# Penalties moved behind a split, last weight loads moved into the first pair, first weights split in the opening: a four-layer residual kernel on one core

## The chip, the core and the metric

The kernel runs on one core of a Trainium2 chip. A core has TensorE for matrix products, VectorE and ScalarE for element-wise work, GpSimd for a little of that, and SyncE, which here only issues DMA transfers. Each engine takes its instructions in order; semaphores tie the engines to each other. The metric is the device time of one execution in microseconds, the lower the better: the median of 3 runs was 900.04 us (898.43 to 900.05).

## The reference

The input x holds 32 sequences of 128 tokens with 512 features, in float32. Four layers follow each other, each added to its input. Per sequence there is a type (0 to 2), a profile (0 to 6), three stencil factors and an expert (0 to 7).

```python
# L0: attention with one score per token and a mask by type (prefix, postfix, all but itself)
attn_in = tanh(einsum('bsd,da->bsa', hidden, W1) + b1)
scores  = einsum('bsa,a->bs', attn_in, v)
p       = softmax(where(mask, scores[:, None, :], NEG_INF)); pooled = p @ hidden / cnt
# L1: adapter chosen by profile, then a layer norm
z = relu(hidden @ down_w[id] + bd);  y = hidden + z @ up_w[id] + bu;  layernorm(y) * g + b
# L2: reaction and diffusion
zX * lap_x(y) + zY * lap_y(y) + zR * y * (1 - y)
# L3: MLP 512 -> 2048 -> 384 shared columns + 128 columns of the sequence's own expert
h = gelu(x @ W1 + b1);  concat(h @ W2 + b2, h @ We[expert] + be)
x = x + L0(x); x = x + L1(x); x = x + L2(x); x = x + L3(x)
```

## The kernel before

The 32 sequences are worked on as 16 pairs. The opening brings pair 0 through layers 0 to 2. Then `step(p, front)` runs for p = 0 to 15: it computes the inner layer (layer 3) of pair p and, in between, layers 0 to 2 ("the front") of pair p + 1. A step has 16 slots t, one for each block of 128 hidden features. TensorE makes in slot t the twelve products of `mlp_in(p, t)` (L920), then a piece of the next pair's front, then the six products of `mlp_out(p, t - 1)` (L937).

To be precise enough, each float32 operand is split into a rounded part (`_hi`) and a rest (`_lo`), and a product is made as three: hi x hi, hi x lo, lo x hi. For a hidden block this is `hidden(p, t)`: ScalarE applies GELU (L484, and L482 for h_hi from block 4 on), VectorE makes h_hi in blocks 0 to 3 (L714) and h_lo in all (L716). `mlp_out` waits for h_lo. For the weights it is ScalarE's `split_weights_hi(w)` (L469 to L471) and VectorE's `split_w1_lo(w)` (L673) and `split_w2_lo(w)` (L678), once for each of the 16 blocks. Blocks 0 to 2 are split around the end of the opening, the rest in the slots of step 0. From then on only the expert columns are split anew (L475, L683).

The weights arrive in eight groups of two blocks (`load_weights(g, es)`): the w1 part (L269), the shared w2 part (L270) and two expert parts (L277), all counted on the semaphore `w_in[g]`, 64 when all four are there. SP issues all these loads; `index` (L218) reads an index into a register, 11 times in all. In the opening SP issues groups 0 to 7 in order, mixed with the loads of the front, and only then the loads of step 0.

The penalties (`penalties(s)`, L725 and L731) are six VectorE instructions that write the masks of the next pair into `prob`; `scores(s)` (L737), in slot 1, adds the scores to them. At a step's start VectorE does in order: `add_residual(p - 1)` (L705), `penalties(p + 1)`, `hidden(p, 0)`.

In the opening ScalarE copies u, the projected x, for both sequences (L509), then the softmax weights (L514). VectorE's `soft(0)` (L751) and `base(0, j)` (L761) stand before and behind the products with these weights. `project` (L952) is the product with the down weights `dw_sb`; for the second sequence of pair 1 it stands in slot 5 of step 0. The order of all this is written out by hand; no scheduler moves it.

Of the kernel before, what the change touches and what calls it, by code (L numbers as in the profile page):

```python
# [34 lines left out]
HI_FROM = 4  # L35

LOAD_EXPERTS, SPLIT_EXPERTS = 3, 6

MANY = 112
MASK_OPS, LAP_OPS = 8, 12  # L40
# [18 lines left out]
def build(nc, x, xT, pt, prof, zXYR, expert, l0_w1, cols_src, dw, db, uw, ub, lng, lnb,  # L59
          w1, w2, b2, we, be, out):  # L60
    with ExitStack() as ctx:
# [154 lines left out]
        def _(sp):  # L216
# [7 lines left out]
            def load_x(s):  # L224
                sp.dma_start(xt[:, :, :], x[bass.ds(2 * s, 2)].rearrange("j p n -> p j n")).then_inc(x_in, 16)
# [37 lines left out]
                for j in range(2):  # L263
                    sp.dma_start(be_sb[:, j, :], every(be, es[j])).then_inc(be_in, 16)

            def load_weights(g, es):

                two, rows_ = slice(2 * g, 2 * g + 2), slice(2 * g * P, 2 * (g + 1) * P)
                sp.dma_start(w1_raw[:, :, rows_], w1[:, rows_].rearrange("(c p) n -> p c n", p=P)).then_inc(w_in[g], 16)  # L269
                sp.dma_start(w2e_raw[:, two, EX:EX + SH],  # L270
                             w2[rows_, :].rearrange("(h p) n -> p h n", p=P)).then_inc(w_in[g], 16)
                for j in range(2):
                    load_expert(g, j, es[j], w_in[g])

# [36 lines left out]
            def opening():  # L311
                for h in range(2):
                    half_c, half_rows = slice(h * DC // 2, (h + 1) * DC // 2), slice(h * D // 2, (h + 1) * D // 2)
                    sp.dma_start(l0_w1_raw[:, half_c, :], l0_w1[half_rows, :].rearrange("(c p) n -> p c n", p=P)).then_inc(hid_in[h], 16)
                    sp.dma_start(xT_v[:, half_c, :], xT[half_rows, 0:TOK].rearrange("(c p) n -> p c n", p=P)).then_inc(hid_in[h], 16)
                load_x(0)
                sp.wait_ge(idx_in, 32)
                e = [index(0, k) for k in range(3)]
                es = [index(1, j) for j in range(2)]
                load_down(e[0], 0, 0)  # L320
                load_down(e[1], 1, 1)
                load_norm_bias(e[0], 0, 0)
                load_up(e[0], 0, 0)
                load_norm_bias(e[1], 1, 1)
                load_up(e[1], 1, 1)
                load_up_bias(e[0], 0, 0)
                load_up_bias(e[1], 1, 1)
                load_gain(e[0], 0, 0)
                load_gain(e[1], 1, 1)
                load_weights(0, es)  # L330
                load_weights(1, es)
                sp.wait_ge(u_done, 2)
                load_down(e[2], 0, 2)
                load_xT(1)
                load_weights(2, es)
                sp.wait_ge(base_made, 1)
                load_norm_bias(e[2], 0, 2)
                sp.wait_ge(up_done, 1)
                load_up(e[2], 0, 2)
                sp.wait_ge(y_made, 1)  # L340
                load_up_bias(e[2], 0, 2)
                load_weights(3, es)
                sp.wait_ge(scaled_made, 1)
                load_gain(e[2], 0, 2)
                load_expert_bias(es, 0)
                load_weights(4, es)
                sp.wait_ge(lap_done, 2)
                load_x_after(1)
                sp.dma_start(b2_sb[:, :], b2.rearrange("a n -> (a n)").partition_broadcast(P)).then_inc(b2_in, 16)
                load_weights(5, es)  # L350

                sp.wait_ge(scaled_made, 2)
                sp.wait_ge(y_made, 2)
                sp.wait_ge(base_made, 2)
                load_weights(6, es)
                load_weights(7, es)

            def step(p, front):

# [9 lines left out]
                for t in range(HC):  # L369
                    if t == 1 and not first:  # L370
                        store(p - 1)
                    if experts_at(t, LOAD_EXPERTS):
                        ahead, c = experts_at(t, LOAD_EXPERTS)
                        if (ahead and front) or not (ahead or first):
                            load_experts(p + ahead, c, es_next if ahead else es)
                    if front and t == 4:
                        load_expert_bias(es_next, s)
                    if front:
                        load_front(t, s, 1, e1, 0)
                    if more:  # L380
                        load_front(t, s + 1, 0, e2, 1)
                    if more and t == LOADS["xT"]:
                        load_xT(s + 1)
                    for j in range(2 if front else 0):
                        if t == LOADS["shift"][j]:
                            shift_rows(s, j)
                    if more and t == LOADS["x"]:
                        load_x_after(s + 1)
# [76 lines left out]

        @block.scalar
        def _(act):
            def split_weights_hi(w):
                act.wait_ge(w_in[w // 2], 64)  # L469
                act.copy(w1_hi[:, :, w * P:(w + 1) * P], w1_raw[:, :, w * P:(w + 1) * P]).then_inc(w1_hi_made, 1)  # L470
                act.copy(w2e_hi[:, w, :], w2e_raw[:, w, :]).then_inc(w2_hi_made, 1)  # L471

            def split_experts_hi(p, c):
                act.wait_ge(w_in[c], 64 + 32 * p)
# [77 lines left out]
            def opening():  # L552
# [9 lines left out]
                act.wait_ge(cols_in, 16)  # L562
                attention_in(0)
                exponentials(0)
                for j in range(2):
                    copy_u(0, j, u_of[j])
                for j in range(2):
                    copy_weights(0, j, at_of[j])
                for j in range(2):
                    act.wait_ge(zT_done, j + 1)  # L570
                    act.wait_ge(dw_in[j], 32)
                    act.activation(th_of(j), zT_of[j], ACT.Relu, bias=db_sb[:, j:j + 1]).then_inc(z_made, 1)
                act.wait_ge(tab, TAB_OPS)
                for j in range(2):
                    reaction(0, j)
                split_weights_hi(0)
                for j in range(2):
                    split_turned(0, j)
                split_weights_hi(1)
                split_weights_hi(2)  # L580

            def step(p, front):
                s = p + 1
# [45 lines left out]
        def _(dve):  # L629
# [189 lines left out]
            def opening():  # L819
# [3 lines left out]
                scores(0)  # L823
                setup_stencil()
                soft(0)
                for j in range(2):
                    base(0, j)
                for j in range(2):
# [3 lines left out]
                for j in range(2):  # L832
# [2 lines left out]
                    dve.wait_ge(lap_done, j + 1)  # L835
                    dve.scalar_tensor_tensor(x3[:, j, :], acc[j][:, :], zy[:, j:j + 1], x3[:, j, :],
                                             ALU.mult, ALU.add).then_inc(x3_made, 1)
                split_w1_lo(0)
                for j in range(2):
                    split_turned(0, j)  # L840
                split_w2_lo(0)
                split_w1_lo(1)
                split_w2_lo(1)

            def step(p, front):
# [3 lines left out]
                for t in range(HC):  # L849
                    if t == 0 and not first:  # L850
                        add_residual(p - 1)
                    if first and t == SPLIT_L0_AT:
                        dve.wait_ge(l0_hi_made, 1)
                        dve.wait_ge(hid_done, 2)
                        dve.tensor_tensor(l0_w1_lo[:, :, :], l0_w1_raw[:, :, :], l0_w1_hi[:, :, :].bitcast(F32),
                                          ALU.subtract).then_inc(l0_lo_made, 1)
                    if front and t == 0:
                        penalties(s)
                    hidden(p, t)
                    if front and t == 1:  # L860
                        scores(s)
                    if front and t == 2:
# [259 lines left out]
```

## Time and profile before

| What | Value |
|---|---|
| median of 3 runs | 900.04 us |
| the profiled execution | 901.16 us, span 899.1 us |
| TensorE matmuls busy | 873.3 us (97%) |
| TensorE weight loads busy | 779.7 us (87%) |
| VectorE busy | 632.6 us (70%) |
| ScalarE busy | 469.0 us (52%) |
| GpSimd busy | 106.4 us (12%) |
| mean granted TensorE clock | 0.989 |
| from 34 to 100 us (about step 0) | VectorE busy 54.91 of 66.00 us |

The profile is of one execution. Its own time is 901.16 us; its span, from the first to the last instruction, is 899.1 us. Busy time of TensorE comes in two kinds of rows: PE for the matmuls, PEld for the loads of their stationary operand, which overlap the matmuls. Matmuls are pipelined and their ends are modelled, so a row can reach past the start of the next. A row of the list in order of time gives its start, its length, the engine and line, what is written from what, and in brackets how long the engine was idle before it and what ended that. SPq is SyncE's queue of transfers.

### The profile page before, as it was taken

What the parts mean: (1) busy time and instruction counts of PE and PEld (TensorE: products, weight loads), DVE (VectorE), ACT (ScalarE), POOL (GpSimd) and SP (SyncE); (2) the same over time, 40 slices, a digit from 0 to 9 for tenths busy, and PEclk for the clock granted to TensorE, in tenths of its full rate; (3) what the DMA queues carried; (4) which work ended last, traced back from release to release, by engine and by line L of the source; (5) the groups of instructions that cost most, each with busy time, mean ns of one, the idle gap of its engine ahead of it and who ended that gap; (6) DMA issues with size and microseconds to landing.
All of it is one profiled execution on the core that took longest, in us unless ns stands there. A gap on an engine that the chain in (4) does not pass through costs nothing.

```text
span 899.1 us, 18850 instructions
## 1 busy us (share of the span) xinstructions
PE 873.3 (97%) x5496; PEld 779.7 (87%) x5496; DVE 632.6 (70%) x1329; ACT 469.0 (52%) x1008; POOL 106.4 (12%) x144
## 2 busy tenths in 40 slices
PE   5788999999999999999999999999999999999998
PEld 3577899989999998898999989999898999989897
DVE  5869968677675867868577776867768587776721
ACT  1567554546455555545646454554545555554432
POOL 1111100111101111100111110011100111110010
PEclk9699999999999999999999999999999999999999
DMA  7975245463644536344453634536354453733300
GB/s 229 346 224 174 82 137 163 114 184 99 164 139 123 152 109 196 104 142 139 131 163 111 174 118 130 168 110 186 101 154 146 125 142 114 195 103 108 107 4 24
DMA packets 150543, 126.65 MB, mean 141 GB/s; under 512 B 17336, under 2 KB 118328, under 8 KB 150524
## 3 DMA queue, kind: packets, MB, share of 16 engines
q1 hardware_dynamic: 150088, 126.35, 47.8%
q8 instruction: 8, 0.13, 0.1%
q10 hardware_dynamic: 436, 0.08, 0.0%
q14 instruction: 11, 0.09, 0.0%
HBM read 102.26 MB, written 8.39 MB: 123 GB/s over the span
## 4 chain that ended last, share of the span: by engine, by line
PE 90%; SPq 5%; DVE 2%; issue 2%; DMA 1%; ACT 0%; ACTq 0%; POOL 0%; DVEq 0%
PE h_ps L920 39%; PE acc L937 38%; PE turn L952 3%; PE sc L1030 2%; SPq L277 1%; SPq L270 1%; PE turn L977 1%; PE wide L969 1%; PE turn L969 1%; PE wide L977 1%; PE wide L981 1%; PE turn L979 1%; PE wide L979 1%; PE turn L981 1%; PE sc L963 1%
## 5 line engine op out<-in xcount | busy, mean ns | idle before, releaser
L482 ACT ACTIVATE h_hi<-h_ps,cols 128x256 fp32r<-128x256 f32 x192 | 91.4, 476 | 297.1 <-PE h_ps L920 297.1
L716 DVE TENSOR_TENSOR h_lo<-h_ps,h_hi 128x256 fp32r<-128x256 f32 x256 | 108.1, 422 | 182.3 <-ACT h_ps L484 180.1
L937 PE MATMUL acc<-w2e_hi,h_hi 128*128 128x512 f32 x512 | 211.8, 414 | 2.0 <-DVE h_lo L716 0.2
L937 PE MATMUL acc<-w2e_lo,h_hi 128*128 128x512 f32 x512 | 201.7, 394 | 0.0
L937 PE MATMUL acc<-w2e_hi,h_lo 128*128 128x512 f32 x512 | 200.8, 392 | 0.0
L920 PEld LDWEIGHTS h_ps<-x3T_hi,w_hi 128*128 128x128 f32 x1024 | 156.1, 190 | 27.2 <-DVE w_lo L673 7.0
L920 PE MATMUL h_ps<-x3T_hi,w_hi 128*128 128x256 f32 x1024 | 165.1, 284 | 4.9 <-DVE w_lo L673 4.1
L920 PE MATMUL h_ps<-x3T_lo,w_hi 128*128 128x256 f32 x1024 | 164.9, 283 | 0.0
L920 PE MATMUL h_ps<-x3T_hi,w_lo 128*128 128x256 f32 x1024 | 164.8, 283 | 0.0
L484 ACT ACTIVATE h_ps<-h_ps,cols 128x256 f32<-128x256 f32 x256 | 114.8, 448 | 60.8 <-PE h_ps L920 54.4
L920 PEld LDWEIGHTS h_ps<-x3T_lo,w_hi 128*128 128x128 f32 x1024 | 141.6, 192 | 0.0
L920 PEld LDWEIGHTS h_ps<-x3T_hi,w_lo 128*128 128x128 f32 x1024 | 141.5, 192 | 0.0
L937 PEld LDWEIGHTS acc<-w2e_hi,h_hi 128*128 128x128 f32 x512 | 97.0, 189 | 21.9 <-issue 8.1
L937 PEld LDWEIGHTS acc<-w2e_hi,h_lo 128*128 128x128 f32 x512 | 96.4, 188 | 22.1
L683 DVE TENSOR_TENSOR w2e_lo<-w2e_raw,w2e_hi 128x512 fp32r<-128x512 f32 x120 | 106.0, 884 | 6.5 <-ACT w2e_hi L475 6.4
L937 PEld LDWEIGHTS acc<-w2e_lo,h_hi 128*128 128x128 f32 x512 | 97.3, 190 | 12.4
L475 ACT CAST w2e_hi<-w2e_raw 128x512 fp32r<-128x512 f32 x120 | 74.5, 621 | 0.0
L442 POOL TENSOR_TENSOR res<-x,b_sb 128x384 f32<-128x384 f32 x32 | 33.4, 1044 | 324.4 <-DMA out_x<-res 306.4
L428 POOL TENSOR_TENSOR rstd<-vpe,half 128x1 f32<-128x1 f32 x32 | 18.3, 573 | 339.7 <-DVE vpe L775 339.7
L688 DVE TENSOR_TENSOR scratch<-xt,scratch 128x512 fp32r<-128x512 f32 x30 | 30.2, 1006 | 22.6 <-ACT scratch L503 22.6
L432 POOL TENSOR_TENSOR ya<-xt 128x510 f32<-128x510 f32 x32 | 33.2, 1037 | 84.9 <-DVE xt L785 84.9
L952 PE MATMUL turn<-dw_sb,xT_raw 128*128 128x128 f32 x248 | 33.8, 280 | 2.0 <-DMA db_sb<-in_db 2.0
(144 smaller groups left out, 1012.8 us busy)
## 6 DMA issues: line engine op xcount, KB each, us to landing
w2e_raw<-in_we SPq DMA_DIRECT2D x256, 128.0 KB, 2.2
scratch<-xt SPq DMA_DIRECT2D x60, 224.0 KB, 3.4
xt<-in_x SPq DMA_DIRECT2D x16, 512.0 KB, 3.6
out_x<-res SPq DMA_DIRECT2D x32, 256.0 KB, 2.1
dw_sb<-in_dw SPq DMA_DIRECT2D x31, 256.0 KB, 2.8
lnb_sb<-in_lnb SPq DMA_DIRECT2D x31, 256.0 KB, 4.2
uw_sb<-in_uw SPq DMA_DIRECT2D x31, 256.0 KB, 4.6
ub_sb<-in_ub SPq DMA_DIRECT2D x31, 256.0 KB, 3.8
```

What stands on the lines that cost most here:

```text
L428: pool.tensor_tensor(rstd[:, j:j + 1], vpe[:, j:j + 1], half[:, :], ALU.pow).then_inc(rstd_made, 1)
L432: pool.tensor_tensor(ya[:, j, 1:D - 1], xt[:, j, 0:D - 2], xt[:, j, 2:D], ALU.add).then_inc(nb_made, 1)
L442: pool.tensor_tensor(res[:, j, 0:SH], x3[:, j, 0:SH], b2_sb[:, :], ALU.add).then_inc(res_made, 1)
L475: act.copy(experts_of(w2e_hi, c), experts_of(w2e_raw, c)).then_inc(e_hi_made, 1)
L482: act.activation(h_hi[:, t % 2, :], h_slot(t), ACT.Gelu, bias=b1_sb[:, t:t + 1]).then_inc(hi_by_act, 1)
L484: act.activation(h_slot(t), h_slot(t), ACT.Gelu, bias=b1_sb[:, t:t + 1]).then_inc(gelu_made, 1)
L683: dve.tensor_tensor(experts_of(w2e_lo, c), experts_of(w2e_raw, c), experts_of(w2e_hi, c).bitcast(F32), ALU.subtract).then_inc(e_lo_made, 1)
L688: dve.tensor_tensor(wide_lo[j], source, wide_hi[j].bitcast(F32), ALU.subtract).then_inc(wide_lo_made[j], 1)
L716: dve.tensor_tensor(h_lo[:, t % 2, :], h_slot(t), h_hi[:, t % 2, :].bitcast(F32), ALU.subtract).then_inc(h_lo_made, 1)
L920: last = pe.matmul(h_slot(t), w[:, c, t * P:(t + 1) * P], v[:, c, :], start=(c == 0 and i == 0), stop=(c == DC - 1 and i == 2))
L937: last = pe.matmul(acc[j][:, :], v[:, t % 2, j * P:(j + 1) * P], w[:, t, cols], start=(t == 0 and i == 0), stop=(t == HC - 1 and i == 2))
L952: last = pe.matmul(dst, xT_v[:, c, j * P:(j + 1) * P], adapter(2 * s + j)[0][:, c, :], start=(c == 0), stop=(c == DC - 1))
```

## The change

There are three parts.

1. In `step` of VectorE, `penalties(s)` now stands behind `hidden(p, 0)` instead of ahead of it.
2. Weight groups 5, 6 and 7 are no longer issued in the opening but in slots 0, 3 and 5 of step 0, in slot 3 behind that slot's load of down weights. The three waits ahead of group 6 are gone.
3. The shared parts of group 0 are issued right behind x, ahead of SP's wait for the indices, and its expert parts behind the two loads of down weights. Index reads stand where they are first needed. ScalarE makes w_hi of block 0 between the two copies of u, of block 1 behind the two ReLUs and of block 2 behind the reaction; VectorE makes w_lo of block 0 behind `soft(0)`.

```diff
+LATE_LOAD = {0: 5, 3: 6, 5: 7}
...
+            def load_shared(g):
                 two, rows_ = slice(2 * g, 2 * g + 2), slice(2 * g * P, 2 * (g + 1) * P)
                 sp.dma_start(w1_raw[:, :, rows_], ...).then_inc(w_in[g], 16)
                 sp.dma_start(w2e_raw[:, two, EX:EX + SH], ...).then_inc(w_in[g], 16)
+            def load_weights(g, es):
+                load_shared(g)
                 for j in range(2):
                     load_expert(g, j, es[j], w_in[g])
...
                 load_x(0)
+                load_shared(0)
                 sp.wait_ge(idx_in, 32)
-                e = [index(0, k) for k in range(3)]
+                e = [index(0, 0)]
+                load_down(e[0], 0, 0)
+                e.append(index(0, 1))
+                load_down(e[1], 1, 1)
                 es = [index(1, j) for j in range(2)]
-                load_down(e[0], 0, 0)
-                load_down(e[1], 1, 1)
+                for j in range(2):
+                    load_expert(0, j, es[j], w_in[0])
...
-                load_weights(0, es)
                 load_weights(1, es)
+                e.append(index(0, 2))
...
-                load_weights(5, es)
-                sp.wait_ge(scaled_made, 2)
-                sp.wait_ge(y_made, 2)
-                sp.wait_ge(base_made, 2)
-                load_weights(6, es)
-                load_weights(7, es)
...
+                    if first and t in LATE_LOAD:
+                        load_weights(LATE_LOAD[t], es)
                     if more and t == LOADS["xT"]:
...
                 exponentials(0)
-                for j in range(2):
-                    copy_u(0, j, u_of[j])
+                copy_u(0, 0, u_of[0])
+                split_weights_hi(0)
+                copy_u(0, 1, u_of[1])
...
+                split_weights_hi(1)
                 act.wait_ge(tab, TAB_OPS)
-                for j in range(2):
-                    reaction(0, j)
-                split_weights_hi(0)
-                for j in range(2):
-                    split_turned(0, j)
-                split_weights_hi(1)
+                reaction(0, 0)
+                reaction(0, 1)
                 split_weights_hi(2)
+                split_turned(0, 0)
+                split_turned(0, 1)
...
                 soft(0)
+                split_w1_lo(0)
+                split_w2_lo(0)
...
+                    hidden(p, t)
                     if front and t == 0:
                         penalties(s)
-                    hidden(p, t)
```

VectorE at a step's start (the loop of the steady pairs). `prob` holds the masks, `h_ps` the hidden block, `w2e` the second layer's weights. Before:

```order
L705 TENSOR_TENSOR res<-acc,res 128x128
L56 ISA
L725 ISA
L725 TENSOR_SCALAR prob<-after,cp 128x128
...
L731 SCALAR_TENSOR_TENSOR prob<-ident,cp,prob 128x128
L710 REGISTER_ALU
L712 REGISTER_ALU
L714 CAST h_hi<-h_ps 128x256
L715 REGISTER_ALU
L716 TENSOR_TENSOR h_lo<-h_ps,h_hi 128x256
L682 ISA
L683 TENSOR_TENSOR w2e_lo<-w2e_raw,w2e_hi 128x2x2x128
```

The same place after the change:

```order
L715 TENSOR_TENSOR res<-acc,res 128x128
L720 REGISTER_ALU
L722 REGISTER_ALU
L724 CAST h_hi<-h_ps 128x256
L725 REGISTER_ALU
L726 TENSOR_TENSOR h_lo<-h_ps,h_hi 128x256
L58 ISA
L735 ISA
L735 TENSOR_SCALAR prob<-after,cp 128x128
...
L741 SCALAR_TENSOR_TENSOR prob<-ident,cp,prob 128x128
L692 ISA
L693 TENSOR_TENSOR w2e_lo<-w2e_raw,w2e_hi 128x2x2x128
```

The two instructions on h have moved ahead of the six on prob; what stands behind is the same (lines are 10 higher in the changed file).

ScalarE in the opening, from the copies of u on. `th` takes u, `prob` the softmax weights, `w_hi` and `w2e_hi` are the weights' rounded parts. Before:

```order
L509 COPY th<-turn 128x128
L509 COPY th<-h_ps 128x128
L514 COPY prob<-small 128x128
L514 COPY prob<-h_ps 128x128
L572 ACTIVATE th<-sc,db_sb 128x128
L572 ACTIVATE th<-acc,db_sb 128x128
L539 ACTIVATE x<-xt,qb,nzr 128x512 x2
L470 CAST w_hi<-w_raw 128x4x128
L471 CAST w2e_hi<-w2e_raw 128x640
```

The same place after the change:

```order
L519 COPY th<-turn 128x128
L474 CAST w_hi<-w_raw 128x4x128
L477 CAST w2e_hi<-w2e_raw 128x640
L519 COPY th<-h_ps 128x128
L524 COPY prob<-small 128x128
L524 COPY prob<-h_ps 128x128
L583 ACTIVATE th<-sc,db_sb 128x128
L583 ACTIVATE th<-acc,db_sb 128x128
L474 CAST w_hi<-w_raw 128x4x128
L477 CAST w2e_hi<-w2e_raw 128x640
L549 ACTIVATE x<-xt,qb,nzr 128x512 x2
```

A pair of casts now stands between the two copies of u, another between the ReLUs and the reaction.

SP at the start of step 0. `w_raw` and `w2e_raw` are the weights, `dw_sb` the down weights of the fourth sequence. Before, behind the three groups (one is shown) and the index reads:

```order
L269 DMA w_raw<-in_w 128x4x256
L270 DMA w2e_raw<-in_w 128x2x384
L277 ISA
L277 DMA w2e_raw<-in_we 128x2x128
L277 ISA
L277 DMA w2e_raw<-in_we 128x2x128
L218 TENSOR_LOAD idx
...
L277 DMA w2e_raw<-in_we 128x2x128
L241 ISA
L241 DMA dw_sb<-in_dw 128x4x128
```

After the change, at the same load:

```order
L282 DMA w2e_raw<-in_we 128x2x128
L282 ISA
L282 DMA w2e_raw<-in_we 128x2x128
L243 ISA
L243 DMA dw_sb<-in_dw 128x4x128
L245 ISA
L245 DMA db_sb<-in_db 128x1
L271 DMA w_raw<-in_w 128x4x256
L272 DMA w2e_raw<-in_w 128x2x384
```

The load of the down weights now stands ahead of the last two weight groups.

## Rows read from the trace of the kernel before

**Rows 1.** Busy time by stretches: span, engines (instructions), clock, DMA share, GB/s
```profile
8.00:9.00 1.00, 1.00 (x4) 0.82 (x3) 0.86 (x5) 0.00 (x0) 0.00 (x0) 1.00 0.01 2
59.00:64.00 5.00, 5.00 (x24) 4.42 (x25) 1.15 (x2) 1.41 (x3) 0.00 (x0) 0.66 0.85 225
66.00:98.00 32.00, 28.72 (x172) 24.02 (x171) 31.34 (x57) 21.17 (x43) 3.55 (x4) 1.00 0.44 132
153.30:206.80 53.50, 53.39 (x345) 48.33 (x345) 38.76 (x82) 28.66 (x63) 6.44 (x8) 1.00 0.48 140
```

**Rows 2.** Waits of TensorE's weight loads, 100 to 899 us: total, times, longest
```profile
PEld acc L937 <- issue: 7.0, 15, 0.5
```

**Rows 3.** TensorE in order of time at the start of pairs 0, 1, 2
```profile
41.20 0.59 PE L948 MATMUL sc<-th,vrep 128*128 128x256 f32 x2
41.44 0.58 PE L937 MATMUL acc<-w2e_hi,h_hi 128*128 128x512 f32 x1
...
105.64 0.59 PE L948 MATMUL sc<-th,vrep 128*128 128x256 f32 x2
106.08 0.49 PE L937 MATMUL acc<-w2e_hi,h_hi 128*128 128x512 f32 x1
...
158.86 0.59 PE L948 MATMUL sc<-th,vrep 128*128 128x256 f32 x2
159.56 0.49 PE L937 MATMUL acc<-w2e_hi,h_hi 128*128 128x512 f32 x1
```

**Rows 4.** ScalarE and VectorE in order of time at the start of pair 2
```profile
156.15 0.45 ACT L484 ACTIVATE h_ps<-h_ps,cols 128x256 f32<-128x256 f32 x1 [2.19 <-PE h_ps L920]
157.06 0.47 DVE L725 TENSOR_SCALAR prob<-after,cp 128x128 f32<-128x128 bf16 x2
...
158.55 0.42 DVE L714 CAST h_hi<-h_ps 128x256 fp32r<-128x256 f32 x1
159.00 0.42 DVE L716 TENSOR_TENSOR h_lo<-h_ps,h_hi 128x256 fp32r<-128x256 f32 x1
...
160.39 0.42 DVE L716 TENSOR_TENSOR h_lo<-h_ps,h_hi 128x256 fp32r<-128x256 f32 x1
```

**Rows 5.** In order of time, step 0, around the wait for down weights
```profile
47.97 0.74 PE L920 MATMUL h_ps<-x3T_hi,w_hi 128*128 128x256 f32 x4 [1.07 <-DVE w_lo L673]
...
55.66 0.37 SPq L241 DMA_DIRECT2D dw_sb<-in_dw  x1
...
58.91 1.22 PE L952 MATMUL turn<-dw_sb,xT_raw 128*128 128x128 f32 x8 [2.02 <-DMA db_sb<-in_db]
...
66.00 0.69 DVE L855 TENSOR_TENSOR l_w_lo<-l_w_raw,l_w_hi 128x512 fp32r<-128x512 f32 x1 [5.85 <-ACT l_w_hi L589]
```

**Rows 6.** Transfers to the tile w2e_raw, 0 to 30 us
```profile
DMA to landing us min/median/max: 5.3/6.6/8.0
```

**Rows 7.** ScalarE and VectorE in order of time, opening and step 0
```profile
15.12 0.27 ACT L509 COPY th<-h_ps 128x128 f32<-128x128 f32 x1 [1.44 <-PE h_ps L952]
...
17.04 0.69 DVE L761 TENSOR_TENSOR x<-wide,lnb_sb 128x512 f32<-128x512 f32 x1 [2.40 <-PE wide L999]
...
27.43 0.60 ACT L470 CAST w_hi<-w_raw 128x512 fp32r<-128x512 f32 x1
27.93 0.72 ACT L471 CAST w2e_hi<-w2e_raw 128x640 fp32r<-128x640 f32 x1
...
45.16 0.62 ACT L503 CAST scratch<-xt 128x512 fp32r<-128x512 f32 x1 [0.61 <-DMA xt<-in_x]
```

**Rows 8.** SP in order of time, opening
```profile
8.24 0.40 SPq L241 DMA_DIRECT2D dw_sb<-in_dw  x1
...
10.47 0.34 SPq L256 DMA_DIRECT2D lnb_sb<-in_lnb  x1
```

**Rows 9.** Index reads of SP, 0 to 62 us: ns min/median/max, first and last start
```profile
L218 SPq TENSOR_LOAD <-idx x11: 263/269/477, 5.1 to 53.8; - x11
```

**Rows 10.** DMA issues on the page: count, KB each, median us to landing
```profile
w2e_raw<-in_we SPq DMA_DIRECT2D x256, 128.0 KB, 2.2
```

More of the change, by code:

```diff
@@ L264, in load_expert_bias @@
                     sp.dma_start(be_sb[:, j, :], every(be, es[j])).then_inc(be_in, 16)
-            def load_weights(g, es):
+            def load_shared(g):
                 two, rows_ = slice(2 * g, 2 * g + 2), slice(2 * g * P, 2 * (g + 1) * P)
@@ L467, in _, with split_w1_hi, split_w2_hi, split_weights_hi @@
         def _(act):
-            def split_weights_hi(w):
+            def split_w1_hi(w):
                 act.wait_ge(w_in[w // 2], 64)
                 act.copy(w1_hi[:, :, w * P:(w + 1) * P], w1_raw[:, :, w * P:(w + 1) * P]).then_inc(w1_hi_made, 1)
+            def split_w2_hi(w):
                 act.copy(w2e_hi[:, w, :], w2e_raw[:, w, :]).then_inc(w2_hi_made, 1)
+            def split_weights_hi(w):
+                split_w1_hi(w)
+                split_w2_hi(w)
             def split_experts_hi(p, c):
@@ L837, in opening @@
                                              ALU.mult, ALU.add).then_inc(x3_made, 1)
-                split_w1_lo(0)
                 for j in range(2):
                     split_turned(0, j)
-                split_w2_lo(0)
                 split_w1_lo(1)
```

## Prediction

> **What bounds the kernel now.** I read the busy time by stretches first, then what the engines waited for, then the instructions in order of time where a wait stands. Only differences of about 0.2% (1.8 us) can be told from no change here. In a pair in the steady part TensorE's matmuls are busy for 53.39 of 53.50 us, so TensorE sets the pace and VectorE (38.76) does not [rows 1]. In most of the first pair it is the other way: from 66 to 98 us VectorE is busy for 31.34 of 32.00 and TensorE's matmuls for 28.72, because VectorE also splits the sixteen weight blocks there [rows 1]. So I look for two things: idle time of TensorE in a steady pair, which comes back in every pair, and whatever shifts the VectorE-bound stretch of the first pair.
>
> The steady pairs look as if there were no idle time, but that is how the matmul rows are drawn: the row of the score product (L948) is longer than the time in which the next product can follow. The weight-load rows show it: 7.0 us before the loads of the output products (L937), 15 times, at most 0.5 each [rows 2]. They sit at the start of a pair. In pair 0 the first output product starts 0.24 us after the score product (41.20, 41.44), in pair 1 0.44 after it, in pair 2 0.70 [rows 3]. In pair 2 h_lo of block 0 is written from 159.00 to 159.42 and the product that needs it starts at 159.56, 0.14 behind; GELU of that block was done at 156.60 (156.15 + 0.45) [rows 4]. What lies between on VectorE is the residual's addition and the penalties, which begin at 157.06.
>
> The Trainium skill ("Perfetto Trace Analysis", Identifying the Most-Contended Engine) has it that matmul busy time is no measure of how near TensorE is to its limit, and that weight-load time is to be taken. By the matmul rows alone the first edit would be worth 0; by the weight-load row about 6 us, and I go by the latter.
>
> **Part 1, penalties behind the first split.** VectorE's six penalty instructions take 157.06 to 158.55, 1.49 us [rows 4]. Behind them now, and before them after the change, stand the cast and the subtraction of block 0 (158.55 to 159.42, 0.87 us). h_lo(0) is then ready near 157.93 instead of 159.42. TensorE wants it at 158.86 + 0.24 = 159.10, so the whole wait goes: 0.70 - 0.24 = 0.46 us in a pair like pair 2, 0.44 - 0.24 = 0.20 in pair 1. Penalties are made in 14 steady pairs (1 to 14): 0.20 + 13 x 0.46 = 6.2 us. The grouped row bounds it from above at 7.0 [rows 2]; below, at 0, if another wait ends at the same time. What is late next is GELU at 156.60 and the residual's addition, done by 157.06; both are over 1 us early. The penalties end at 159.42 as before, so what stands behind them (expert split, block 1's split, which ends at 160.81, scores) keeps its time. In pair 0 there is no such wait and nothing is gained.
>
> **Part 2, last weight blocks in the first pair's slots.** Before, SP (SyncE's queue) issues weight groups 5, 6 and 7 ahead of everything of the first pair. So the down-projection weights for sequence 3 are issued only at 55.66, and TensorE stands 2.02 us for them, until 58.91 [rows 5]. After, groups 6 and 7 are issued behind that load, in slots 3 and 5. SP then waits for out_done 2, the end of block 1's output products, which is where TensorE begins its wait of 1.07 us before 47.97, so at 46.90; with two expert loads between, the down load is issued near 48.5 (estimate). Issue to use, 55.66 to 58.91, is 3.25, so it is there by 52, over four microseconds before TensorE comes to stand at 56.89 (58.91 - 2.02) [rows 5]. Gain 2.0.
>
> Behind the stall TensorE's granted clock falls: from 59 to 64 us it is 0.66 on average, at 1.2 GHz for the most part, where it is 1.00 in the steady stretch [rows 1, 5]. That costs 5 x (1 - 0.66) = 1.7 us. With no stall I take it back in full; the other end is 0, if the clock falls all the same.
>
> Does this reach the end? Behind it VectorE stands 5.85 us for ScalarE's cast of l0_w1, which follows TensorE's block 6, until 66.00 [rows 5]. It has the time to start earlier, and from 66 on it is VectorE-bound, so the whole chain moves with its start. Nothing of these 3.7 us is absorbed below 5.85.
>
> Groups 6 and 7 come later than before. Group 7 is issued near 55 to 57 and, with the longest landing of a weight-block transfer (8.0 us) [rows 6], is there by 65; ScalarE splits its first block in slot 11, past 80 us. Cost 0.
>
> **Part 3, weight group 0 loaded and split in the opening.** The shared halves of group 0 are issued right behind x, in front of SP's wait for the indices; the queue moves 2 GB/s from 8 to 9 us, so there is a hole for these 0.9 MB [rows 1]. The transfers behind come forward by about as much as is filled in, 1.2 MB or some 3 us. This matters at one place: x of pair 1 lands at 45.16, when ScalarE has stood 0.61 us for it [rows 7]. From there ScalarE (table load, GELU of block 2) and VectorE pass it on to TensorE up to the stall of part 2. Gain 0.6 (0 if x comes no earlier; at most about 1.1, if a collision with GpSimd's residual goes too).
>
> ScalarE's casts of block 0 take 27.43 to 28.65, 1.22 us, and now stand between the two copies of u. There it is idle for 1.44 us, from 13.68 to 15.12 [rows 7]: hidden, with 0.2 us to spare, if group 0 has landed by 13.9. Estimate of that: the first index read starts at 5.1 and the fifth ends by 8.24, 0.63 each; the two down loads take 8.24 to 10.47; after the change one read, the two down loads, three reads and one expert load (0.6) precede the last part of group 0, so it is issued near 5.1 + 0.63 + 2.23 + 1.9 + 0.6 = 10.5 [rows 8, 9]. It lands 2.2 us later by the median of such loads, at 12.7 [rows 10], and 8.0 later by the worst [rows 6]. I take 12.7, since the queue is nearly empty there, and cost 0. VectorE's two subtractions of block 0, some 1.5 us together (one of 128x512 takes 0.69) [rows 5], fit into its 2.40 us idle before 17.04 [rows 7]. They leave the end of the opening, but are not missed there by anyone: TensorE waits for x3 to be turned, not for them. Gain 0. Block 1's casts fall into ScalarE's long idle stretch: 0.
>
> The Trainium skill ("DMA: Bandwidth & Descriptors", Queues, rings and completion order) says that each DMA engine takes a queue's descriptors in ring order. By that rule the early 0.9 MB stands in front of the down weights and experts and delays them; it is what makes rival C possible. The hole at 8 us speaks for little delay.
>
> **Sum.** 6.2 + 2.0 + 1.7 + 0.6 = 10.5 us. Against the profiled execution: 901.16 - 10.5 = 890.7. That execution is 1.1 above the median of the runs, 900.04, so as a median I expect 889.6.
>
> **Rivals.**
> A. Only part 1 works: the down weights are late in the new order too, or the first pair is held by VectorE alone. For it: VectorE is busy 98% from 66 on. Against: its 5.85 us of idle time just before. 900.0 - 6.2 = 893.8.
> B. Only the first pair gains: at a pair's start something else ends together with h_lo(0). For it: no row names the releaser of that wait. Against: the 0.14 us distance. 900.0 - 4.3 = 895.7.
> C. Group 0 lands late in the opening and ScalarE, which runs in order, stands in front of the second copy of u; with it all of the softmax chain. With the median landing of that stretch, 6.6 [rows 6], it comes at 17.1, 3.2 us past 13.9; with 8.0 at 18.5, 4.6 past. 889.6 + 3.2 to 4.6 = 892.8 to 894.2.
> D. Slower. The penalties stand now between the splits of block 0 and block 1. If block 1's h_lo or the scores are what TensorE meets next, each of 14 pairs loses 1.49 and gains 0.46: 14.4 us more, less 4.3, so 910. It decides at h_lo(1), 160.81 at present; TensorE asks for it one block (53.5/16 = 3.3 us) after 159.56, at 162.9, so 2.1 us of slack stand against 1.49, and penalties in the old order delay it as much.
> E. Nothing to measure, since gains and losses of parts 2 and 3 cancel and part 1 is void: 900.
>
> **How the numbers follow.** Forecast 0.72 (its own range 888 to 891.5: the clock's 1.7 may stay, x may give 1.1), A 0.09, B 0.06, C 0.07, D 0.03, E 0.03. Range 887.9 to 893.9: it holds the forecast, A, and most of C. All but D and E are faster by over 0.2%: 0.94; within it 0.03, slower 0.03. The time given is that of the forecast.
>
> **What would show it.** Right: the first output product of a pair 0.24 us behind the score product; a pair of 53.0 instead of 53.5 us; the weight-load idle row near 1 us; no wait of the L952 product for its down weights and a granted clock of 1.00 from 55 to 64; VectorE's stall for l0_w1 down from 5.9 to about 2; the second u copy still near 15.1. Wrong: a stall of ScalarE in front of its first weight cast (C), the pair still at 53.5 (B), or a new wait for the blocks of groups 5 to 7.

## The result and the profile after

The changed kernel takes 893.60 us (median of 4 runs, 893.44 to 894.17), the kernel before, in runs beside it, 900.04 (4 runs, 898.43 to 900.67). The ratio is 0.9932, with a 95% interval of 0.9915 to 0.9949. The forecast was 889.6, so the gain is 6.4 us where 10.5 were expected. The profiled execution takes 893.63, its span is 891.6 (before 901.16 and 899.1).

| | before | after |
|---|---|---|
| end of the opening (first product of weight block 0) | 34.02 | 36.70 |
| first product of pair 1's step | 101.33 | 98.36 |
| from there to the end of the span | 797.8 | 793.2 |
| span | 899.1 | 891.6 |

This table is how the two traces are best compared: the opening loses 2.7 us, step 0 gains 5.65, and everything behind it gains 4.5.

**The opening.** TensorE in order of time, after (line L962 is `project`, L973 the products with the softmax weights, L1009 base):

```profile
13.12 2.07 PE L962 MATMUL turn<-dw_sb,xT_raw 128*128 128x128 f32 x8 [1.13 <-DMA db_sb<-in_db]
...
17.46 0.80 PE L973 MATMUL sc<-prob,th 128*128 128x128 f32 x2
18.05 1.64 PE L1009 MATMUL wide<-xt,prob 128*128 128x512 f32 x2
19.53 0.39 PE L973 MATMUL acc<-prob,th 128*128 128x128 f32 x2
19.75 1.02 PE L1009 MATMUL turn<-xt,prob 128*128 128x512 f32 x2
```

and before:

```profile
11.44 1.94 PE L952 MATMUL turn<-dw_sb,xT_raw 128*128 128x128 f32 x8
...
15.66 0.49 PE L963 MATMUL sc<-prob,th 128*128 128x128 f32 x2
15.98 1.02 PE L999 MATMUL wide<-xt,prob 128*128 128x512 f32 x2
```

A new wait of 1.13 us for the down weights stands there. The product behind it is 1.68 us late, the softmax weights' product 1.80 (17.46 for 15.66). Then two rows are longer (0.80 and 1.64 for 0.49 and 1.02), which adds another 0.9 (19.75 for 17.06).

The long rows are products at the lower level of the clock, though the row of that stretch reads 1.00. The same form of product (128x128, x8) in the changed kernel, in "changed kernel, x ahead" and in "down weights first, splits late", two of the experiments below, each with the row of 14 to 16 us (in the last kernel, of 9 to 12 us):

```profile
14.98 1.91 PE L962 MATMUL h_ps<-res,xT_raw 128*128 128x128 f32 x8
14.00:16.00 2.00, 2.00 (x11) 2.00 (x11) 0.92 (x4) 0.77 (x3) 0.00 (x0) 1.00 0.98 311
...
15.10 1.81 PE L962 MATMUL h_ps<-res,xT_raw 128*128 128x128 f32 x8
14.00:16.00 2.00, 2.00 (x12) 2.00 (x11) 0.34 (x2) 0.66 (x2) 0.00 (x0) 0.50 0.97 339
...
11.47 1.06 PE L955 MATMUL h_ps<-res,xT_raw 128*128 128x128 f32 x8
9.00:12.00 3.00, 2.37 (x17) 1.91 (x16) 1.09 (x4) 0.72 (x2) 0.00 (x0) 1.00 0.89 257
```

The trace's entries for the clock begin only at 19.28 us in the changed kernel, at 15.51 in the kernel before; a stretch ahead of the first entry counts as 1.00. The single products tell the level: most of this form take 421 ns inside an entry of 0.50 and 275 inside one of 1.00, and in the seven profiles that have some ahead of the first entry those take 421. So in the changed kernel the upper level came 3.8 us later, and that is the 0.9 us.

SP's queue and the transfers show why the wait is there, after:

```profile
3.27 0.47 SPq L271 DMA_DIRECT2D w_raw<-in_w  x1
3.78 0.91 SPq L272 DMA_DIRECT2D w2e_raw<-in_w  x1
5.99 0.40 SPq L243 DMA_DIRECT2D dw_sb<-in_dw  x1
6.57 0.63 SPq L245 DMA_DIRECT2D db_sb<-in_db  x1
```

```profile
7.00:8.00 1.00, 1.00 (x3) 0.38 (x2) 1.00 (x5) 0.00 (x0) 0.00 (x0) 1.00 0.95 352
8.00:9.00 1.00, 1.00 (x3) 0.84 (x3) 0.85 (x5) 0.00 (x0) 0.00 (x0) 1.00 1.07 388
10.00:11.00 1.00, 0.37 (x2) 0.24 (x2) 0.00 (x0) 0.47 (x1) 0.00 (x0) 1.00 1.14 326
...
59.00:64.00 5.00, 5.00 (x34) 4.58 (x33) 3.00 (x7) 3.69 (x10) 0.00 (x0) 1.00 1.04 312
66.00:98.00 32.00, 28.69 (x167) 23.53 (x166) 31.17 (x57) 20.68 (x40) 3.55 (x4) 1.00 0.46 135
```

The hole is indeed filled (388 GB/s from 8 to 9 us for 2 [rows 1]), but the down weights, issued 2.25 us earlier than before (5.99 for 8.24 [rows 8]), are used 1.7 later, 6.5 us behind the issue of their bias (6.57 to 13.12). The Trainium skill ("DMA: Bandwidth & Descriptors", Queues, rings and completion order) has it that a DMA engine takes the descriptors of a ring in order. The trace agrees: the down weights are issued 2.2 us behind the 0.9 MB (3.78, 5.99) and come 1.7 us later than without them.

**Step 0.** TensorE, ScalarE and VectorE in order of time, after:

```profile
39.40 2.07 PE L1033 MATMUL sc<-xT_raw,l_w_raw 128*128 128x256 f32 x8
41.12 0.83 PE L930 MATMUL h_ps<-x3T_hi,w_hi 128*128 128x256 f32 x4
...
46.18 0.60 ACT L513 CAST scratch<-xt 128x512 fp32r<-128x512 f32 x1
...
50.76 0.47 PE L947 MATMUL acc<-w2e_hi,h_hi 128*128 128x512 f32 x1 [0.89 <-DVE h_lo L726]
...
57.63 1.06 PE L962 MATMUL turn<-dw_sb,xT_raw 128*128 128x128 f32 x8
...
63.05 0.69 DVE L865 TENSOR_TENSOR l_w_lo<-l_w_raw,l_w_hi 128x512 fp32r<-128x512 f32 x1 [2.00 <-ACT l_w_hi L599]
```

The waits of [rows 5] and [rows 7] are gone: none for the down weights, none of ScalarE for x, and VectorE's stall of 5.85 us for l0_w1 is 2.00. The clock row of 59 to 64 us reads 1.00 for 0.66, and the stretch bound by VectorE (66 to 98) is as full as before. The first score product lasts 2.07 us (3.22 before, at 36.72), since the clock is back at its upper level sooner behind it: block 1 starts 4.42 us behind block 0, where it was 5.57. So 1.15 of the opening's loss came back in this execution. That is no fixed return: block 1 starts 4.42 us behind block 0 in the repeated profile of this kernel too, but 5.27 and 5.71 in "changed kernel, x ahead" and "opening only", and 4.33 to 5.75 in the seven profiles with the old opening.

**The steady pairs.** TensorE at the start of pair 2, after:

```profile
155.81 0.59 PE L958 MATMUL sc<-th,vrep 128*128 128x256 f32 x2
156.05 0.58 PE L947 MATMUL acc<-w2e_hi,h_hi 128*128 128x512 f32 x1
156.47 0.39 PE L947 MATMUL acc<-w2e_lo,h_hi 128*128 128x512 f32 x1
...
208.95 0.59 PE L958 MATMUL sc<-th,vrep 128*128 128x256 f32 x2
```

VectorE there, and the waits of the weight loads from 100 to 899 us:

```profile
154.01 0.41 DVE L724 CAST h_hi<-h_ps 128x256 fp32r<-128x256 f32 x1
154.46 0.42 DVE L726 TENSOR_TENSOR h_lo<-h_ps,h_hi 128x256 fp32r<-128x256 f32 x1
154.80 0.47 DVE L735 TENSOR_SCALAR prob<-after,cp 128x128 f32<-128x128 bf16 x2
```

```profile
PEld acc L947 <- issue: 0.2, 1, 0.2
```

h_lo is ready at 154.88 for a product at 156.05, and the distance from the score product is 0.24 us as forecast (0.70 in [rows 3]). The row of waits fell from 7.0 [rows 2] to 0.2. Yet the pair became shorter by 0.36 only: 208.95 - 155.81 = 53.14 for 53.50 [rows 1]; over all pairs from pair 2 on the mean is 53.15 for 53.49. Where before the next product followed the first output product after 0.33 us, it now follows after 0.42 (156.05, 156.47). Before:

```profile
159.56 0.49 PE L937 MATMUL acc<-w2e_hi,h_hi 128*128 128x512 f32 x1
159.89 0.40 PE L937 MATMUL acc<-w2e_lo,h_hi 128*128 128x512 f32 x1
```

So 0.09 us of each wait had been useful to the product behind it.

### The profile page after: what moved, and what is told of

Read it like the earlier page. It is cut to its first block, busy times and chain, and to the rows that moved or that the text cites. A ratio compares the mean times of both kernels' runs of the same rounds, so it can differ in the third digit from the quotient of the medians.

```text
span 891.6 us, 18849 instructions
## 1 busy us (share of the span) xinstructions
PE 868.3 (97%) x5496; PEld 779.4 (87%) x5496; DVE 631.3 (71%) x1329; ACT 468.8 (53%) x1008; POOL 105.2 (12%) x144
## 4 chain that ended last, share of the span: by engine, by line
PE 92%; DVE 4%; issue 1%; DMA 1%; ACT 1%; ACTq 0%; SPq 0%; POOL 0%; DVEq 0%
PE h_ps L930 40%; PE acc L947 38%; PE turn L962 3%; PE sc L1040 2%; PE wide L979 1%; PE sc L973 1%; PE wide L987 1%; PE wide L991 1%; PE wide L989 1%; PE turn L987 1%; PE turn L979 1%; PE turn L989 1%; DMA db_sb<-in_db 1%; PE turn L991 1%; PE sc L958 1%
## 5 line engine op out<-in xcount | busy, mean ns | idle before, releaser
L724 DVE CAST h_hi<-h_ps 128x256 fp32r<-128x256 f32 x64 | 26.8, 419 | 12.1 <-ACT h_ps L494 11.6
```

The lines of the kernel that those rows point to most:

```text
L724: dve.tensor_copy(h_hi[:, t % 2, :], h_slot(t)).then_inc(hi_by_dve, 1)
```

## The experiments

All numbers of a trace are of one profiled execution, and executions differ by 1 us and more, nearly all of it ahead of pair 1. They also ran on three chips, one for each set. Two things helped to read them. First, the medians. Second, the span can be cut at the first product of pair 1's step: what lies behind that is 797.8 us in every kernel with the penalties in their old place and 793.2 to 793.3 in every one with the new place, whatever else was changed. "Pair 1" below is that start, in us.

| kernel | median | ratio (95%) | opening ends | pair 1 | behind it |
|---|---|---|---|---|---|
| penalties only | 894.80 | 0.9957 [0.9943, 0.9972] | 33.27 | 99.06 | 793.2 |
| late loads only | 897.88 | 0.9989 [0.9979, 0.9999] | 33.61 | 96.91 | 797.8 |
| opening only | 898.02 | 0.9985 [0.9976, 0.9993] | 35.31 | 98.05 | 797.8 |
| without the opening's part | 895.45 | 0.9949 [0.9934, 0.9964] | 33.88 | 100.83 | 793.3 |
| changed kernel again | 893.61 | 0.9934 [0.9921, 0.9948] | 36.94 | 98.60 | 793.3 |
| down weights first | 894.12 | 0.9934 [0.9920, 0.9947] | 36.70 | 98.74 | 793.3 |
| splits late | 893.98 | 0.9933 [0.9919, 0.9946] | 35.95 | 98.73 | 793.2 |
| x ahead, old opening | 892.41 | 0.9916 [0.9902, 0.9929] | 34.10 | 97.02 | 793.3 |
| the same again | 892.63 | 0.9926 [0.9912, 0.9940] | 34.07 | 97.30 | 793.2 |
| down weights first, splits late | 892.61 | 0.9926 [0.9912, 0.9939] | 34.44 | 97.00 | 793.2 |
| changed kernel, x ahead | 893.48 | 0.9939 [0.9926, 0.9953] | 35.79 | 98.10 | 793.2 |
| x ahead, penalties in old place | 896.19 | 0.9969 [0.9957, 0.9980] | 33.08 | 95.63 | 797.8 |

The kernel before stood at 899.47 (23 runs), 899.35 (9) and 899.39 (11) beside the three sets.

**First set: the parts one by one.**

Penalties only (on the kernel before):

```diff
-                    if front and t == 0:
-                        penalties(s)
                     hidden(p, t)
+                    if front and t == 0:
+                        penalties(s)
```

> The kernel before with the first part of the change alone (penalties behind the first split). Theory 1 (the wait at a pair's start was smaller than I read it: after the score product the next output products already lose 0.09 us in the pipeline, so a pair is worth 0.36 and not 0.46 us): 0.11 + 13 x 0.36 = 4.8 us less, 895.2. Theory 2 (the recorded working, 6.2 us): 893.8. Theory 3 (part 1 is void and the gain came from the first pair): 900.0. In the trace: pair to pair 53.13 us by theory 1, 53.04 by theory 2, 53.50 by theory 3.

Measured: 4.7 us less, pairs 53.17 apart. The mechanism holds, its size is 4.5 and not 6.2. A side finding: in this execution TensorE waited only 0.67 us for the down weights, and its clock stayed up behind that wait; it had fallen earlier, behind the wait of 1.91 us for block 3. TensorE:

```profile
47.62 0.94 PE L920 MATMUL h_ps<-x3T_hi,w_hi 128*128 128x256 f32 x4 [1.91 <-DVE w_lo L673]
58.18 1.16 PE L952 MATMUL turn<-dw_sb,xT_raw 128*128 128x128 f32 x8 [0.67 <-DMA db_sb<-in_db]
```

```profile
48.00:51.00 3.00, 3.00 (x14) 2.81 (x14) 2.90 (x9) 2.37 (x6) 1.84 (x2) 0.50 1.11 341
51.00:56.00 5.00, 5.00 (x33) 4.51 (x32) 4.64 (x10) 3.70 (x9) 0.00 (x0) 0.96 0.85 260
56.00:64.00 8.00, 7.33 (x48) 6.34 (x48) 4.10 (x8) 5.30 (x15) 0.00 (x0) 1.00 0.66 188
```

Nothing that issues these weights was changed. So a stall of 2.02 us [rows 5] is not what every execution of the old order pays for the down weights. The cold stretch cost as much here, 3 x 0.50 + 5 x 0.04 = 1.7 us, but behind another wait.

Late loads only (on the kernel before: the `LATE_LOAD` table and its use, groups 5 to 7 and their three waits out of the opening):

> The kernel before with the second part alone (groups 5 to 7 issued in slots 0, 3 and 5 of step 0). Theory 1 (the stall for down weights and the slow clock behind it go): 2.0 + 1.7 = 3.7 us less, 896.3, with the wait of L952 for its down weights gone and VectorE's stall at l0_w1 down from 5.85 to about 2.1. Theory 2 (the clock falls all the same): 2.0 less, 898.0. Theory 3 (the last groups now come too late somewhere): no gain, 900.0 or more.

Opening only (on the kernel before: SP's new order up to group 1 and the new places of the splits of blocks 0 to 2):

> The kernel before with the third part alone (group 0 loaded and split in the opening). Theory 1: it lengthens the opening by 2.7 us, as in the changed kernel (first product of block 0 at 36.7 instead of 34.0), since the down weights queue behind the 0.9 MB; SP's stream is 2 us ahead and TensorE late, so the stall for down weights in step 0 goes too, and the sum is 2.7 - 1.1 - 0.6 - 3.7, about 2.7 less, 897.3. Theory 2 (the opening's loss stays and nothing comes back): 902.7. Theory 3 (the longer opening in the changed kernel has to do with the other parts): opening at 34.0, 899.4 or less.

Without the opening's part (the changed kernel with SP's opening and the splits as before):

> The changed kernel with the third part undone (parts 1 and 2 alone). Theory 1 (part 3 is what lost the expected gain): opening ends at 34.0 again, 4.8 + 3.7 = 8.5 us less than before, 891.5, and faster than the changed kernel by about 2. Theory 2 (part 3 is neutral or good in sum, since it moves SP's stream and the clock's return forward): 893.6 or more.

Measured: 1.6, 1.5 and 4.0 us less than before, where the first theories had 3.7, 2.7 and 8.5. The late loads alone gain 1.6; on top of the penalties no gain shows (894.80 and 895.45, intervals overlapping). The first time is that of theory 2, 898.0, but not its reason: the clock reads 1.00 from 40 to 70 us in that profile, and VectorE's stall is 2.00. The wait for the down weights is gone, as expected, but one for x stands ahead of it: ScalarE 1.67 us with the late loads alone, TensorE behind it 2.11. In the kernel without the opening's part, ScalarE, TensorE, and the stretch behind:

```profile
46.42 0.62 ACT L499 CAST scratch<-xt 128x512 fp32r<-128x512 f32 x1 [2.44 <-DMA xt<-in_x]
...
49.22 1.22 PE L916 MATMUL h_ps<-x3T_hi,w_hi 128*128 128x256 f32 x4 [3.02 <-DVE w_lo L669]
```

```profile
49.00:55.00 6.00, 5.78 (x21) 5.20 (x22) 5.86 (x14) 4.39 (x9) 2.45 (x3) 0.50 0.89 267
```

x of pair 1 is issued at 38.33 and lands 8.1 us later. ScalarE, in order, stands 2.44 us for it with the splits of block 3 behind, TensorE stands 3.02 for these, and behind that its clock is at the lower level, 0.50 of full speed from 49 to 55 us. In the recorded sum this gate was the term of 0.6. It is larger: it swallows what is gained ahead of it, and the slow clock behind it takes back some of what part 2 gains there, so the parts don't add up. This profile is of one of the longer executions (896.13, of 892.50 to 896.18); the shortest has nearly the time of the kernel with x ahead below, so the gate does not seem to cost as much in each. The opening alone also removes the wait for the down weights, since SP reaches their issue at 52.56 (55.66 before), so parts 2 and 3 had one stall between them.

**Second set: which of the opening's edits costs, and is x the gate.**

The changed kernel again:

> The changed kernel once more, beside the other three on the same chip. All theories: 893.6, within 0.2%.

893.61. Down weights first (on the changed kernel):

```diff
                 load_x(0)
-                load_shared(0)
...
                 load_down(e[1], 1, 1)
+                load_shared(0)
```

> The changed kernel with the shared part of group 0 issued behind the two loads of down weights instead of ahead of them. Theory 1 (the 0.9 MB ahead of the down weights in the queue is what lengthens the opening): the first down weights land near 9 instead of 13.1 us, the first product of block 0 is back at 34.0 or earlier, and x of pair 1 still comes early, so 2.7 us less than the changed kernel, 890.9. Theory 2 (the opening is longer because ScalarE's or VectorE's splits stand in it): 36.7 as before and 893.6. Theory 3 (as theory 1, but group 0 now lands after 14 us, so ScalarE stands in front of its cast and the second copy of u is late): opening between 34.5 and 36.

Measured: no gain, 894.12, and none of the three theories in full. TensorE's wait for down weights is gone, but ScalarE and TensorE now show another:

```profile
15.06 0.62 ACT L473 CAST w_hi<-w_raw 128x512 fp32r<-128x512 f32 x1 [1.53 <-DMA w2e_raw<-in_we]
...
16.69 0.50 PE L966 MATMUL sc<-prob,th 128*128 128x128 f32 x2 [1.81 <-ACT prob L517]
```

```profile
17.00:20.00 3.00, 3.00 (x8) 1.44 (x7) 0.85 (x2) 1.00 (x3) 0.00 (x0) 0.51 1.04 355
```

This is the recorded rival C, in a kernel where group 0 comes later than in the changed one: ScalarE stands in front of its first weight cast, the softmax weights are late, TensorE stands 1.81 us, and its clock is at the lower level for the next three us. The opening ends at 36.70 as in the changed kernel, by another way.

Splits late (on the changed kernel: ScalarE's and VectorE's splits of blocks 0 to 2 back in their old places, the loads early):

> The changed kernel with its loads as they are, but the splits of blocks 0 to 2 back where the kernel before has them. Theory 1 (the splits are hidden in both places, the loads' order makes the opening's length): opening at 36.7 and the time of the changed kernel, 893.6. Theory 2 (the splits in the opening cost): opening near 34 and 891. Theory 3 (they pay: without them block 0 waits behind x3): 894.5 or more.

Measured: 893.98, the wait for the down weights 1.29 us, and no long products behind it (0.61 and 1.02); the opening ends at 35.95. So the wait comes from the loads alone, and accounts for most of the opening's loss. The rest, 0.9 us in long products, is the clock: its upper level begins at 17.76 us here and at 19.28 and 19.52 in the two profiles of the changed kernel. With the early splits in and the same loads, in "opening only" and "changed kernel, x ahead", it came back at 17.08 and 16.67, behind waits of 1.73 and 1.89 us for the down weights. So the splits are not needed for it. In the five profiles with the 0.9 MB ahead of the down weights the opening ends between 35.31 and 36.94, in the seven with the old opening between 33.08 and 34.10.

x ahead (the kernel without the opening's part, and):

```diff
-                load_weights(4, es)
                 sp.wait_ge(lap_done, 2)
                 load_x_after(1)
+                load_weights(4, es)
```

> Parts 1 and 2 alone, and x of pair 1 issued ahead of weight group 4 instead of behind it. Theory 1 (without part 3 the landing of x, at 44.6 to 46.4 us, is a gate that ScalarE stands at for 0.6 to 2.4 us, and it swallows what parts 1 and 2 gain ahead of it and cools TensorE's clock): x issued near 34, landed by 42, no wait of ScalarE for it, block 3 not later than 47, so some 3 us less than parts 1 and 2 alone, 892 or less. Theory 2 (x is no gate; the gain is lost elsewhere): 895.4, as without the move.

Measured: 892.41, 3.0 less than without this edit, with intervals that don't overlap; the repetition in the third set has 892.63, 2.8 less, and an interval that overlaps slightly. x is issued at 34.01 for 38.33. ScalarE and TensorE:

```profile
44.54 0.60 ACT L499 CAST scratch<-xt 128x512 fp32r<-128x512 f32 x1
...
46.82 0.63 PE L916 MATMUL h_ps<-x3T_hi,w_hi 128*128 128x256 f32 x4
...
49.12 0.47 PE L933 MATMUL acc<-w2e_hi,h_hi 128*128 128x512 f32 x1 [0.71 <-DVE h_lo L712]
```

No wait for x, none of block 3. The transfer itself is as slow as before, 8.0 us from issue to landing; the gain is that SP issues it 4.3 us earlier, ahead of the four loads of group 4. By medians this one move is worth more than the whole third part (895.45 to 893.61), and costs the opening nothing.

**Third set: the opening repaired, and the terms by themselves.**

Down weights first, splits late (both of the edits above on the changed kernel):

> The changed kernel with the shared part of weight group 0 issued behind the two loads of down weights instead of ahead of them, and the splits of blocks 0 to 2 at their old places. Theory (the 2.7 us of the opening come from the place in the queue ahead of the down weights, and in the earlier variant with down weights first from ScalarE, which stood 1.53 us in front of its first cast): both are gone here, so the product of the down weights starts near 11.5 us, the first product of weight block 0 near 34.0, x of the next pair is there before ScalarE wants it, and the time is that of the kernel with x ahead, 892.4. Rival (early transfers of group 0 cost the opening about 2 us wherever they stand, for they delay base, norm and index transfers behind them): block 0 at 36 us and 893.6 to 894.

Measured: 892.61 (892.28 to 892.80), the opening ends at 34.44. Neither wait is there. The five runs all lie under the changed kernel's lowest (893.23), though the intervals of the ratios overlap. The 0.9 MB are not free here either. VectorE:

```profile
16.86 0.69 DVE L764 TENSOR_TENSOR x<-wide,lnb_sb 128x512 f32<-128x512 f32 x1 [3.11 <-DMA lnb_sb<-in_lnb]
```

It waits for the norm bias, now behind the weights, and uses up the 1.4 us by which the products ahead of it came sooner. They came sooner because the clock was at its upper level from 9.00 us on in this execution, not by the order of the loads. The end is near where it was before (34.44, 34.02).

Changed kernel, x ahead:

> The changed kernel with x of pair 1 issued ahead of weight group 4. Theory (in the changed kernel x is no gate any more, since ScalarE did not wait for it at 46.2 us; x ahead helped only where the opening's loads were in their old order): nothing to gain, 893.6 as the changed kernel, first product of block 0 still near 36.9. Rival (x ahead is worth 1.2 us by itself): 892.4.

Measured: 893.48. In the changed kernel x is no gate, as its trace says (no wait at 46.18). The opening ends 1.1 us sooner than expected, 35.79, and nothing of it reaches the time.

x ahead, penalties in the old place:

> Late weight loads and x ahead of group 4, the opening as before, and the penalties at their old place, ahead of the first split: against the kernel with x ahead it isolates the move of the penalties, with no gate in the first pair. Theory (the wait at a pair's start is 0.46 us on the row but 0.36 in the pair's period, and 0.1 of pair 1 less): a pair of 53.50 us again, and 4.5 us over 14 pairs, so 892.4 + 4.5 = 896.9. The recorded working's value, 6.2 us, would make it 898.6.

Measured: 896.19, pairs of 53.47 to 53.51 us, 797.8 behind the start of pair 1: 4.5 by the cut span. By the medians beside each other it is 3.6 (892.63), within their intervals of about 1 us each.

x ahead, old opening, again:

> The kernel with penalties moved, late weight loads and x ahead of group 4, the opening as before, once more, beside the others: 892.4, that is 1.2 us below the changed kernel (893.6). If the two are equal it comes out at 893.6.

892.63. By medians this kernel is about 1 us faster than the changed one (892.41 and 892.63 for 893.60 and 893.61; the intervals of the ratios overlap), and 7 us faster than the kernel before. It has the lowest times here, with "down weights first, splits late" beside it.

## Why the prediction was wrong

The direction, the waits and the places were right in parts 1 and 2. Two terms and one assumption on the baseline were not. The measured 893.60 lies outside the forecast's own 888 to 891.5 and inside the wide range only because that was drawn to hold the rivals. It comes within 0.2 us of rival A's 893.8 by chance: A has no gain in the first pair, and step 0 gained 5.65 us in the traces.

1. **Part 1, 6.2 us: mechanism right, size wrong.** The distance of score and output product went to 0.24 as worked out. The term is 4.5, since it took the whole wait as gain: the product behind a short wait had followed 0.09 sooner. That makes 14 x 0.09 = 1.3 of the missing 1.7 us; the other 0.4 is not explained. Rival D (scores or block 1's h_lo late) did not occur. The Trainium skill ("Perfetto Trace Analysis", Identifying the Most-Contended Engine) sets the weight loads' busy share above that of the matmuls; here that share rises from 86.7 to 87.4% for the whole change (779.7 of 899.1, 779.4 of 891.6 us), and which wait went is read from the idle time ahead of the loads. That row fell by 6.8 and bounded the gain without measuring it.
2. **Part 3, "cost 0": the step that failed.** The working asked when group 0 lands (12.7 against 13.9) and took the queue as nearly empty there. It named the delay of the down weights behind the 0.9 MB, but put no time on it ("the hole at 8 us speaks for little delay") and asked only about ScalarE. They became 1.7 us late, the clock's upper level came later too, and the opening became 2.7 us longer; 1.15 came back through the clock in these two executions. ScalarE, which the working watched, was never late in this kernel: its two casts (15.39 to 16.64) lay in its idle time. The result lies in the range of rival C (892.8 to 894.2), but not by C's way; the transfers named there as the danger were the right suspects, with the wrong engine waiting for them.
3. **Part 3, x 0.6: too small a picture.** The forecast's upper value was 1.1. The edit to x alone is worth 3.0 us (2.8 in the repetition) where parts 1 and 2 are in. The early loads opened the gate too: the changed kernel is 1.8 us below the one without them in spite of the longer opening (by medians of two sets; the intervals of the ratios overlap).
4. **Part 2, 2.0 and 1.7: seen in the trace, overpriced against the median.** Stall and cold stretch were there in the profiled execution and are gone after. But the profiled execution, 901.16, was slower than each of the 4 timed runs. Cut at pair 1, with 2.05 us around the span, the median of before starts pair 1 at 900.04 - 2.05 - 797.8 = 100.2 and the changed kernel at 893.60 - 2.05 - 793.25 = 98.3: 1.9 us gained ahead of pair 1, where 2.97 stand between the traces. The working carried the 1.1 us between execution and median through unchanged, as if the stall were in both. What the other executions of the kernel before paid is not shown, since one profile of it is kept; the penalties-only profile, with the same loads, has 0.67 us of the 2.02.

In sum, between the traces: 4.5 + 5.65 - 2.68 = 7.5 us, for 10.5. Part 1 is short by 1.7 and the opening by 2.7, step 0 is over by 1.35. Between the medians another 1.1 goes, by point 4.

Left open: what makes x land between 44.5 and 46.4 in orders that differ little, and why the clock reaches its upper level anywhere between 9.2 and 15.6 us in profiles with the old opening. That 896.19 - 892.63 = 3.6 stands against 4.5 could hint that the penalties' new place costs about 1 us in step 0. The traces speak against it: from block 1 to pair 1 are 57.87 us with the old place, 57.35 and 57.48 with the new one.

## What to carry to other kernels

Before a load is moved forward, list what it is moved in front of and who waits for each of these; a hole in the transfers is not a hole for the loads queued behind it. Where several stalls follow one another on an in-order engine or queue, price the chain up to the next fixed arrival (here x) and not each stall: one load moved forward was worth more than three groups moved back. And when a profiled execution is slower than the median, look whether the difference is the very stall that is to be removed. Cutting the span at a point behind which all executions are alike shows it.

## What the runs showed of the chip

- The clock row says nothing about the first 9 to 20 us: the trace has no entry there, and the stretch counts as 1.00. The length of a product tells the level there, 421 ns for 275 (128x128, one product). This is how the two long rows at 17.46 and 18.05 are read.
- A wait of TensorE can be paid twice, as the clock can fall with it: 0.51 from 17 to 20 us behind 1.81 us with the down weights first, 0.50 from 49 to 55 behind 3.02 without the opening's part. It need not: behind 2.11 us with the late loads alone it stayed at 1.00.
- Behind the opening's idle time of TensorE (4.26 us ahead of the stencil's product in the changed kernel) the clock is at the lower of its levels, 1.2 GHz: 0.50 from 34 to 39 us. The row of 39 to 40 us reads 0.80 before and 0.62 after, though the opening ended 2.7 us later. In these two executions the return did not move along with the work, which gave 1.15 us back. Over the 14 profiles it comes between 36.5 and 41.7 us, so this is no rule.
- Transfers of 512 KB for x took 5.9 to 8.1 us from issue to landing in the crowded stretch of 34 to 46 us, where the page of the profile has 3.5 as the median of the whole run.
